# A two-layer image network on 8 cores: filler matmuls of TensorE on a spare bank taken out

### What is the reference?

```python
x = x + _L0_conv_ref(_gn(x), ...)      # group norm, masked 3x3 conv to 32, relu, 1x1 conv to 8
x = x + _L1_conv_ref(_gn(x), ...)      # x is (32, 8, 256, 256), f32

def _L1_conv_ref(x, ...):              # G = 4 groups, WID = 10 channels each
    h = _gconv1x1(h, fc0_w, fc0_b)     # lift to 40 channels
    for i in range(4):
        h1 = _spectral_conv(h, sp_w1[i], sp_w2[i])
        h2 = _gconv1x1(h, w_w[i], w_b[i])
        h = h1 + h2
        if i < 3:
            h = _gswish(h, betas[i])
    h = _gswish(_gconv1x1(h, fc1_w, fc1_b), betas[3])
    return _gconv1x1(h, fc2_w, fc2_b)

def _spectral_conv(x, w1, w2):         # 24 x 12 modes kept, mixed 10 x 10 channels per mode
    xf = jnp.fft.rfft2(x)
    lo = jnp.einsum('bgixy,gioxy->bgoxy', xf[:, :, :, :M1, :M2], w1c)
    hi = jnp.einsum('bgixy,gioxy->bgoxy', xf[:, :, :, Hh - M1:, :M2], w2c)
    ...
    return jnp.fft.irfft2(out_ft, s=(Hh, Ww))
```

### What does the change do?

The function `spin` and its calls are removed, nothing else moves: TensorE comes straight to the wait for the first product, and straight to the wait for the mixed modes.

```diff
-                def spin(bank, count):
-                    for _ in range(count):
-                        nc.tensor.matmul(PS[:, bank, 0:504], gm[:, 0, :], rtab.rearrange("p a b c -> p (a b c)")[:, 0:504], start=True,
-                                         stop=True)
...
                 for lay in range(LAYERS):
                     if lay:
-                        spin(3, 2)
                         mode_sums(lay)
-                    spin(2, 3 if lay % 2 == 0 else 1)
                     inverse_rows(lay)
                     pixels(lay)
```

### What does the profiler show before the change?

How to read it: one execution, slowest core, us unless ns; L and a number is a source line. 1 busy time by engine, 2 the same in 40 slices (tenths; PEclk the granted TensorE clock), 3 DMA queues, 4 the chain that set the end, 5 groups by cost and what they waited for, 6 DMA issues and landing times.

```text
span 2005.3 us, 66903 instructions; the slowest of 8 cores (1992.9 to 2005.3 us)
## 1 busy us (share of the span) xinstructions
PE 1909.0 (95%) x30788; PEld 792.7 (40%) x30788; DVE 1270.5 (63%) x1781; ACT 1347.8 (67%) x1317; POOL 48.1 (2%) x55
## 2 busy tenths in 40 slices
PE   4799999999989999999999999999999999999998
PEld 1355542222235554222324555322232555522222
DVE  6777755555657775565666776556566677555554
ACT  1144449999824446999964442899994444299998
POOL 6100000000000000000000000000000000000000
PEclk9799999999989999999999999999999999999999
DMA  8211121221040112122023111013213111100000
GB/s 214 79 43 28 28 49 33 59 56 27 16 108 19 27 28 49 43 68 45 19 48 90 28 28 50 10 48 72 29 18 88 52 28 28 51 1 11 17 17 12
DMA packets 64272, 88.47 MB, mean 44 GB/s; under 512 B 10896, under 2 KB 60016, under 8 KB 61808
## 3 DMA queue, kind: packets, MB, share of 16 engines
q1 hardware_dynamic: 59817, 78.20, 16.6%
q10 hardware_dynamic: 4175, 5.98, 1.1%
HBM read 66.51 MB, written 17.63 MB: 42 GB/s over the span
## 4 chain that ended last, share of the span: by engine, by line
PE 84%; ACT 8%; DVE 4%; issue 2%; DVEq 1%; ACTq 1%; another core or an unknown queue 0%; POOL 0%
PE PS L788 22%; PE PS L801 20%; PE PS L723 10%; PE PS L731 8%; PE PS L676 7%; PE PS L534 4%; PE PS L608 3%; PE PS L638 3%; ACT work L881 2%; PE PS L544 1%; ACT hmem L881 1%; ACT gst L881 1%; ACT hmem L875 1%; PE PS L654 1%; PE PS L594 1%
## 5 line engine op out<-in xcount | busy, mean ns | idle before, releaser
L788 PE MATMUL PS<-hmem,single 32*128 32x512 f32 x4096 | 522.6, 617 | 8.6 <-DVE work L1210 3.7
L881 ACT ACTIVATE work<-PS 128x1536 f32<-128x1536 f32 x304 | 440.1, 1448 | 2.6 <-PE PS L788 1.9
L788 PEld LDWEIGHTS PS<-hmem,single 32*128 32x128 f32 x4096 | 184.3, 183 | 346.4 <-ACT work L883 149.3
L801 PE MATMUL PS<-work,f2w 128*32 128x512 f32 x2432 | 297.4, 599 | 0.0
L856 ACT ACTIVATE gst<-PS 128x264 f32<-128x264 f32 x80 | 29.7, 425 | 386.3 <-PE PS L659 195.1
L875 ACT ACTIVATE hmem<-PS 128x2048 f32<-128x2048 f32 x132 | 248.0, 1879 | 59.2 <-PE PS L731 43.2
L1210 DVE COPY work<-PS 128x512 f32<-128x512 f32 x304 | 210.2, 691 | 94.5 <-PE PS L788 93.9
L1166 DVE STREAM_TRANSPOSE work<-hmem 128x2048 f32<-128x2048 f32 x108 | 238.3, 2274 | 45.7 <-ACT hmem L875 45.7
L883 ACT ACTIVATE work<-work 128x512 f32<-128x512 f32 x304 | 190.0, 625 | 0.0
L731 PE MATMUL PS<-late,gst 24*128 24x256 f32 x2816 | 186.4, 398 | 0.0
L881 ACT ACTIVATE gst<-PS 128x1536 f32<-128x1536 f32 x128 | 184.7, 1443 | 0.0
(11 more groups left out here) (154 smaller groups left out, 1827.2 us busy)
## 6 DMA issues: line engine op xcount, KB each, us to landing
work<-in_x SPq DMA_DIRECT2D x161, 128.0 KB, 2.5
wspec<-in_spec_w SPq DMA_DIRECT2D x96, 90.0 KB, 2.1
hmem<-x_d SPq DMA_DIRECT2D x16, 528.0 KB
x_d<-work SPq DMA_DIRECT2D x64, 128.0 KB, 3.4
wspec<-in_spec_w SPq DMA_DIRECT2D x96, 60.0 KB, 2.1
single<-blockw_d SPq DMA_DIRECT2D x4, 768.0 KB, 6.8
work<-x_d SPq DMA_DIRECT2D x48, 64.0 KB
wspec<-x_d SPq DMA_DIRECT2D x48, 64.0 KB
```

The source lines that it names most:

```text
L788: mm = nc.tensor.matmul(PS[:, fc_bank(p, r), :], block_w[32 * r:32 * r + 32, k, g, :], unit(u)[32 * r:32 * r + 32, g, :], start=True, stop ...
L801: mm = nc.tensor.matmul(PS[32 * c:32 * c + 32, bank, :], f2w[:, k, g, :], act(p)[:, c, :], start=first, stop=not first, tile_position=(0, ...
L881: nc.scalar.activation(act(p)[:, 1:4, :], PS[:, bank:bank + 3, :], ACT.Silu).then_inc(s_silu, 1)
```

### What were the times without the change?

| what | value |
|---|---|
| time, median of 3 runs | 2017.44 us (2010.98 to 2093.42) |
| the profiled execution | 2007.13 us |
| its span, slowest core | 2005.3 us (cores 1992.9 to 2005.3) |
| PE busy | 1909.0 us (95%) |
| DVE busy | 1270.5 us (63%) |
| ACT busy | 1347.8 us (67%) |
| chain that ended last, share of PE | 84% |
| mean granted TensorE clock, core 0 | 0.983 |
| L638 (the matmuls of `spin`), PE busy | 63.1 us, x112 |

### What did the forecast say?

TensorE was taken to bound the kernel (84% of the chain that ended last). Savings of 3.3 us per image, 13 us for four, less 10 us of clock given back, net about 3 us: 2010 us, range 1994 to 2046 us.

### Did it help?

Slower: a run takes 1.1% more time than it did.

The changed kernel took 2033.37 us (median of 4 runs, 2026.4 to 2047.51) against 2017.03 us before; the ratio is 1.0106 with a 95% interval of 1.0065 to 1.0147. Some executions of every kernel here, 2093.42 us of the kernel before among them, have one die at a lower granted clock and are some per cent longer; ratios and comparisons leave them out.

What follows compares the result with a forecast made beforehand.

Steps and rivals of the forecast that it cites:

- the sign: Whole kernel: net about 3 us saved; chances 0.03 faster by over 2%, 0.82 within 2%, 0.15 slower by over 2%.
- The step that failed: Outside layer 0, TensorE idles 1.5 to 2.7 us at a time; over 3 us preceded the clock's fall, so it holds.
- The way to end slower that the prediction named: Layers 1 to 3: gaps drop the clock, 8 us at 12 places, near 2100 us; some, 2045; over 2% slower: 0.15.
- The mode sums: Ahead of the mode sums: without fillers they start 0.4 us earlier, saving 0.4 us three times per image, 1.2 us.
- Layer 2's mixing: Layer 2, three fillers of 2.73 us: VectorE's mixing takes about as long, so removing them saves 0.1 us.
- the single fillers of layers 1 and 3: Layers 1 and 3, ahead of the inverse rows: the single fillers hide wholly in waits.
- the first term: Layer 0: three fillers at half clock end 2.0 us after VectorE, so removing them saves 2.0 us per image.
- the second: Layer 0: inverse rows and first pixel matmuls run at 1.2 GHz, costing 2 to 3 us per image, 10 us in all.

### Why was the prediction wrong?

The change was forecast to save about 3 us (2010 us, most likely within 2%). It made the kernel 1.1% slower (2017.03 to 2033.37 us; ratio 1.0106, and 1.0102 when the same two kernels ran again), about 20 us. The measured time lies inside the stated range of 1994 to 2046 us; the sign was wrong. The working gives 3 us less than the 2017.44 us known then, which is 2014 and not 2010 us; nothing in it leads to the 4 us between.

**Main cause.** Without the fillers TensorE's clock falls to 1.2 GHz at places where it had held 2.4 GHz. Layer 2's inverse rows had no half clock before the change in any of 32 places (8 cores, 4 images), and had it in 31 after; the stages from layer 1 on became 10.0 and 9.8 us longer in two profiles. In the compared runs 29.7 us of the mean core's span were lost to the granted clock before (the span times one minus the mean granted clock), and 52.8 us after: 23.1 us more, while the rest of the span shrank by only 7.2 us. That the work of the fillers held the clock was shown by giving it back in parts, the other fillers kept one column wide: with only the fillers ahead of the inverse rows at full width the clock held there, the median matmul of the inverse rows took 218 ns again instead of 313, and the ratio was 1.0008; with only those ahead of the mode sums at full width no half clock was left in the sums of layers 1 and 3, and the ratio was 1.0006. With all of them one column wide, lost clock grew by 19.3 us. How much of the slowdown this is worth is less sure: the stages around the fillers' places became some 9 us longer, of the mean core's 16 (below), and taking away the fillers' work but not their instructions cost 0.3% (1.0001 to 1.0061), not 1%.

**The step that failed: that the clock would hold in layers 1 to 3, as TensorE's new idle times of 1.5 to 2.7 us are shorter than the 3 us it had idled once before the clock fell.** This took one idle stretch of 4.9 us, in which the clock fell after more than 3 us, for a limit. In layer 2 of the changed kernel the idle times were 1.6 us, then 5.95 us of mode sums, then 2.5 us, each gap shorter than that, and the clock fell in 31 of 32 places, between 0.2 us before and 1.5 us after the start of the inverse rows. One gap was enough at times: in 21 of 96 places in layers 1 to 3 the clock fell within 1.5 us of the start of the mode sums, right behind the gap of 1.6 us (in image 1 of core 4, layer 1, it is the only gap in the 9 us before), and it did so in none once the fillers ahead of the sums were back at full width. That was not for want of busy time in the sums: TensorE was busy for 5.89 of their 5.95 us. The two gaps seem to add up: with the first one filled, the second dropped the clock in layer 2 in 19 of 32 places. For the stages from layer 1 on about 5 us were forecast as saved; the two profiles have 10.0 and 9.8 us lost. The way to end slower that the prediction named, 8 us at each of 12 places, had the right mechanism at more than four times its price: at the place traced, one fall in layer 2 costs 1.7 us (inverse rows 3.73 us instead of 2.07), as the clock is back when they end, and the mean over the 32 places is 1.0 us.

The Trainium skill ("TensorE: Matmul & The Clock Gate", "Part 1: The HAM clock gate") puts it the other way round from how I reasoned: "the default state is throttled, and activity releases the throttle." The trace agrees in this: with the waits of layer 2 filled with matmuls the clock held in 32 of 32 places, and with TensorE idle in them it fell in 31.

**The mode sums: wrong.** 0.4 us were to be saved at each of 12 places since the sums start earlier. They do, but they end 0.90 us after VectorE's last product in both kernels (648.55 and 649.45 before, 650.71 and 651.61 after), as each sum has to wait for its product. The filler that ran over the first product was caught up within the ten. A start was priced where only the end counts.

**Layer 2's mixing, and the single fillers of layers 1 and 3: right.** In layer 2, 0.1 us was forecast and 0.19 us measured (2.73 to 2.54 us between the sums and the inverse rows). The single fillers were said to hide wholly, and layer 1 has 1.07 us between its sums and its inverse rows in both kernels (649.45 to 650.52, 651.61 to 652.68).

**Layer 0: right in the first term, close in the second.** 2.0 us saved in each image was forecast, 1.95 us measured (4.67 to 2.72 us). The price of half clock in the inverse rows and first pixels was forecast at 2 to 3 us, an estimate that named no row; the inverse rows took 3.84 instead of 2.07 us, 1.77 us more. Over the four images layer 0 came out 1.4 us longer in one profile and 2.6 us shorter in another.

**The part of the loss that is not explained.** The two profiles put 11.4 and 7.2 us of loss into the stages near the change, about 9 us; the mean core lost 15.9 us (1995.0 to 2010.9), and the time of a run 19.2 us (2002.6 to 2021.8 in the mean). By subtraction some 7 us lie in the conv, the last layer's pixels and the fc stage. In one profile of the changed kernel these stages were 14.2 us longer than before, in another of the same program 4.2 us shorter, so single profiles can't price them. Two runs bear on the cause and don't settle it. With the fillers kept as instructions but one column wide the ratio was 1.0031 (1.0001 to 1.0061), and without them 1.0102 (1.0060 to 1.0144), on another chip: the lost clock is nearly the same, 19.3 and 23.1 us, but the rest of the span shrank by 12.3 us in one and by 7.2 us in the other. And moving TensorE's instruction stream by 112 instructions in the changed kernel did not change its ratio (1.0105).

In these stages, and around the sums of layer 0, TensorE now and then stands still for 1.5 to 6.5 us, waiting for nothing that the profile shows, and the clock falls in or behind some of these stalls. The eight profiles have 192 such stalls of over 1.5 us after the setup. In 191 of them TensorE went on 1.2 to 1.8 us after a 16 KB packet of the instruction queue q8 had landed, and only 8% of all the time lies that close behind such a packet. The 4.9 us of idle time from which the prediction took its limit is one of them. So they look like waits for TensorE's next instructions; no run changed the packets alone, so that is read from the traces and not tested. They don't make up the missing 7 us: in the far stages they come to 4.5 us for each core before, and to 6.9 and 0.0 us in the two profiles of the changed kernel. The Trainium skill ("Runtime: NRT & Kernel Launch", "Instruction fetch mechanics") says that an engine's code is streamed in blocks by a DMA queue of its own while it runs, at a cost that is mostly hidden; the trace has the blocks, 242 instruction packets of 3.96 MB in this queue, and if the stalls are late blocks, the cost was not hidden there. In the fc stage VectorE, too, waits for 3.5 us or more at times (at most 7.2 us), for what the profile calls another core or an unknown queue: 19 times in the first profile of the changed kernel, 10 in the second and never in that of the kernel before. What it waits for, and whether the fillers bear on it, stays open.

### What carries over to other kernels?

Filler matmuls that stand wholly inside a wait cost nothing, as the single ones ahead of layer 1's inverse rows did here, and fillers can hold TensorE's clock for the stage behind them: judge them by the granted clock of the stage that follows, not by their own busy time. To ask whether the clock will hold without them, take neighbouring gaps together with the light work between them, and don't take one long idle stretch as the limit. And a consumer that follows its producer piece by piece gains nothing from an earlier start; compare its end with the producer's end.

### What did the runs show of the hardware that I had not expected?

- The clock fell after idle times of 1.6 and 2.5 us with 5.95 us of mode sums between them, though each gap is shorter than the 3 us that the clock had outlived in the kernel before. It also fell right behind the gap of 1.6 us, in 21 of 96 places.
- Either group of fillers was as good as both: one group alone at full width, with the other at one column, ran within 0.1% of the kernel before, although lost clock was 11.6 and 5.4 us higher, since the rest of the span shrank by 11.6 and 3.2 us.
- Fourteen matmuls of one column in each image, added beside the wide ones, made the mean core 11.3 us longer (2001.2 to 2012.5), 0.2 us for each if it is all theirs.
- The same program stalled in the last pixel stage of image 1 on all 8 cores in one execution (26.5 to 30.2 us instead of 23.1), and on none in another.
- 191 of 192 stalls of TensorE in which it waits for nothing that the profile shows ended 1.2 to 1.8 us after a 16 KB instruction packet landed.
